# A decoder on one core: in the turn of the last FFN, VectorE takes one quarter of the first layer, the cross values are multiplied at the turn's beginning, and one norm is applied ahead of another's statistics

## The diff under test

It acts in turn 16, and has three parts.

1. The cross values of sequence 14 (`by_token(..., ctx, xwv)`) are multiplied at the beginning of the turn, into bank 5, in place of three of the eight `keep_clock` products, and no longer between the two layers of the FFN, in bank 6. Their rounding and their rest move to the front of the turn on ScalarE and VectorE as well, and TensorE waits for that rest before the scores.
2. The fourth quarter of the FFN's first layer is made by VectorE alone (bias and relu out of PSUM, rounding, rest), ahead of the rest of the third quarter; ScalarE does the third alone.
3. The norm of the FFN's sum is applied (`ln_apply(2, ...)` into `xn2`) before the statistics of the cross attention's sum (`ln_stats(3, ...)`), which it followed before.

```diff
--- before.py
+++ after.py
@@ -919,15 +919,16 @@
                     project(0, wq)
                 if b is not None:
                     pe.wait_ge(ctx_ready, b + 1)
-                    if not last_ffn:
-                        by_token(7, ctx, xwv).then_inc(v2_ps, 1)
+                    if last_ffn:
+                        pe.wait_ge(counts_ready, b - 1)
+                    by_token(5 if last_ffn else 7, ctx, xwv).then_inc(v2_ps, 1)
                     if last_cross:
                         pe.wait_ge(x2_ready, b)
                         keep_clock(2, 3)
                     elif not first(b):
                         pe.wait_ge(logit_ready, b)
                     if last_ffn:
-                        keep_clock(0, 8)
+                        keep_clock(0, 5)
                     pe.wait_ge(xn2_ready, b + 1)
                     turn_tiles(6, xn2).then_inc(xn2T_ps, 1)
                 if a is not None:
@@ -953,8 +954,7 @@
                     ffn_in(0, 2)
                     ffn_in(1, 3)
                 if b is not None:
-                    if not last_ffn:
-                        pe.wait_ge(v2_ready, b + 1)
+                    pe.wait_ge(v2_ready, b + 1)
                     if last_cross:
                         keep_clock(2, 3)
                     pe.wait_ge(qT_ready, b + 1)
@@ -989,8 +989,6 @@
                     keep_clock(2, 6)
                 if r is not None and not last_ffn and not last_cross:
                     count_choices()
-                if last_ffn:
-                    by_token(6, ctx, xwv).then_inc(v2_ps, 1)
                 def ffn_out(t, lo, hi):
                     for ff in range(lo, hi):
                         last = mm3(ps[:, 4, t * D:(t + 1) * D], fT, w2, cols(ff, t * P, P), cols(ff, 0, D),
@@ -1270,6 +1268,8 @@
                     act.wait_ge(v2_ps, seq + 1)
                     copy(v2[0], bank(bank_no)).then_inc(v2_hi, 1)
 
+                if last_ffn:
+                    values(b, 5)
                 if b is not None:
                     act.wait_ge(xn2T_ps, b + 1)
                     copy(xn2T[0], bank(6)).then_inc(xn2T_hi, 1)
@@ -1323,8 +1323,6 @@
 
                 if last_ffn:
                     hidden(2, 0)
-                    hidden(3, 1)
-                    values(b, 6)
                 else:
                     if f is not None:
                         hidden(2, 0)
@@ -1595,6 +1593,8 @@
 
                 if a is not None:
                     row_max(0)
+                if last_ffn:
+                    rest(v2[1], bank(5), v2[0], v2_hi, b + 1, v2_ready)
                 if f is not None:
                     ln_apply(1, f, lambda t: y[:, t, :], y, z_ready)
                 if b is not None:
@@ -1647,8 +1647,16 @@
                 if f is not None:
                     hidden(1)
                 if last_ffn:
+                    dve.wait_ge(w1_ps, (f + 1) * 4)
+                    dve.wait_ge(fT_ready, f * 4 + 2)
+                    for n in range(2):
+                        last = dve.tensor_scalar(relu[:, 1, n, :], bank(1)[:, n, :], b1_sb[:, 6 + n:7 + n], 0.0,
+                                                 ALU.add, ALU.max)
+                    then(last)
+                    then(dve.tensor_copy(fT[0][:, 6:8, :], relu[:, 1]))
+                    dve.tensor_tensor(fT[1][:, 6:8, :], relu[:, 1], fT[0][:, 6:8, :].bitcast(F32), ALU.subtract)\
+                        .then_inc(fT_ready, 1)
                     hidden(2)
-                    hidden(3)
                 if last_cross:
                     rest(prT[1], bank(7), prT[0], prT_hi, b + 1, prT_ready)
                 if r is not None:
@@ -1658,8 +1666,6 @@
                         dve.wait_ge(egap_ready, r)
                     dve.tensor_tensor(gap[:, :], best[:, 1, :], best[:, 0, :], ALU.subtract)\
                         .then_inc(gap_ready, 1)
-                if last_ffn:
-                    rest(v2[1], bank(6), v2[0], v2_hi, b + 1, v2_ready)
                 for g in (2, 3):
                     if f is not None and not last_ffn:
                         hidden(g)
@@ -1708,6 +1714,8 @@
                     for h in range(H):
                         dve.wait_ge(aT_ps, a * 4 + (h + 1))
                         dve.tensor_tensor(aT[:, h, :], ps[:, h, 0:ATW], mask[:, :], ALU.mult).then_inc(aT_ready, 1)
+                if last_ffn:
+                    ln_apply(2, f, lambda t: x_tile(f, t), xn2, xn2_ready)
                 if b is not None:
                     hold(dve, x2_ready, b + 1)
                     ln_stats(3, b, lambda t: x_tile(b, t))
@@ -1716,8 +1724,6 @@
                 if nxt is not None:
                     dve.wait_ge(xn_kept, nxt)
                     ln_apply(0, nxt, lambda t: x_tile(nxt, t), xn_next, xn_ready)
-                if last_ffn:
-                    ln_apply(2, f, lambda t: x_tile(f, t), xn2, xn2_ready)
                 for p in splits_of(i)[1:]:
                     for n in range(3):
                         part_rest(p, n)
```

## The program it belongs to

```python
# per layer of self attention (H = 4 heads of 64, M = 128 features, FF = 1024)
h = layernorm(batch + attn, gamma, beta)
out = jnp.maximum(h @ W1 + b1, 0.0) @ W2 + b2
# cross attention
q, k, v = image @ Wq.T + bq, text @ Wk.T + bk, text @ Wv.T + bv
attended = softmax(q @ k.T * D ** -0.5) @ v
# the whole
x = x + self_attention_and_ffn(layernorm(x))
x = x + cross_attention(layernorm(x), ctx)
x = x + mixture_of_experts(layernorm(x))
```

## Baseline

| what | value |
|---|---|
| median of 3 runs | 858.62 us (854.95 to 859.61) |
| the profiled execution | 857.89 us, span 856.1 us |
| PE busy | 809.0 us (94%) |
| DVE busy | 628.2 us (73%) |
| ACT busy | 434.6 us (51%) |
| POOL busy | 398.6 us (47%) |
| chain that ended last | PE 82%; DVE 7%; issue 4%; ACT 2%; DMA 2%; POOL 2% |

### Its profile

One profiled execution on the slowest core, in us unless ns is written; L12 is line 12 of the kernel. 1 busy time (PEld: TensorE's weight loads), 2 busy tenths in 40 slices (PEclk: granted clock), 3 DMA queues, 4 the chain that ended last, 5 costly groups with the idle time before them and its releaser, 6 DMA issues.

```text
span 856.1 us, 21015 instructions
## 1 busy us (share of the span) xinstructions
PE 809.0 (94%) x5921; PEld 762.4 (89%) x5922; DVE 628.2 (73%) x1770; ACT 434.6 (51%) x1184; POOL 398.6 (47%) x567
## 2 busy tenths in 40 slices
PE   6889999999999999999999999999989999999990
PEld 5878999998999999899999989999987799999990
DVE  4437788787898878889887888888666566666660
ACT  4244726445472644537264453726242376767660
POOL 3340323444335344433534443352444357677776
PEclk9889999999999999999999999999999999999995
DMA  9537782827457482745738274573499457777770
GB/s 277 186 111 271 264 288 78 306 83 266 151 196 252 133 302 82 271 157 190 256 129 306 80 270 160 187 267 117 170 425 345 118 104 128 122 125 124 125 102 7
DMA packets 105673, 161.19 MB, mean 188 GB/s; under 512 B 10672, under 2 KB 69616, under 8 KB 104752
## 3 DMA queue, kind: packets, MB, share of 16 engines
q1 hardware_dynamic: 79616, 115.62, 40.6%
q0 software_dynamic: 15792, 35.17, 16.9%
q10 hardware_dynamic: 10224, 9.89, 4.4%
HBM read 50.14 MB, written 112.47 MB: 190 GB/s over the span
## 4 chain that ended last, share of the span: by engine, by line
PE 82%; DVE 7%; issue 4%; ACT 2%; DMA 2%; POOL 2%; POOLq 0%; SPq 0%; DVEq 0%; another core or an unknown queue 0%; ACTq 0%
PE ps L795 70%; PE ps L806 5%; PE ps L1020 3%; PE ps L1118 2%; PE ps L1140 2%; DVE stat L1450 1%; DMA out<-narrow,sidx 1%; POOL out L786 1%; DVE fT_lo L1468 1%; DVE xn L1461 1%; DVE attnT_lo L1468 1%; DMA raw_wT<-in_omegaT 1%; POOL rstd L607 1%; ACT relu_v L1266 1%; ACT fT_hi L1265 0%
## 5 line engine op out<-in xcount | busy, mean ns | idle before, releaser
L786 POOL DMA_INDIRECT out<-narrow,sidx x79 | 122.4, 1550 | 55.3 <-DVE sidx L1846 18.5
L795 PE MATMUL ps<-w_hi,fT_hi 128*128 128x256 f32 x256 | 79.4, 310 | 1.5 <-DVE fT_lo L1468 1.4
L1191 ACT ACTIVATE xn3T<-ps 128x512 f32<-128x512 f32 x17 | 10.2, 598 | 135.4 <-issue 107.2
L1252 ACT ACTIVATE phi<-ps,nmax 128x128 f32<-128x128 f32 x256 | 73.1, 373 | 5.9 <-DVE nmax L1589 5.8
L795 PE MATMUL ps<-hT_hi,w_hi 128*128 128x256 f32 x256 | 73.1, 285 | 1.5 <-DVE hT_lo L1468 1.5
L795 PE MATMUL ps<-hT_hi,w_lo 128*128 128x256 f32 x256 | 72.4, 283 | 0.0
L795 PE MATMUL ps<-hT_lo,w_hi 128*128 128x256 f32 x256 | 72.4, 283 | 0.0
L795 PE MATMUL ps<-w_hi,fT_lo 128*128 128x256 f32 x256 | 72.2, 282 | 0.0
L795 PE MATMUL ps<-w_lo,fT_hi 128*128 128x256 f32 x256 | 72.1, 282 | 0.0
L605 POOL TENSOR_TENSOR veps<-mv,eps_ln 128x2 f32<-128x2 f32 x48 | 10.9, 227 | 129.4 <-DVE mv L1454 128.5
L1468 DVE TENSOR_TENSOR fT_lo<-relu_v,fT_hi 128x512 fp32r<-128x512 f32 x64 | 57.1, 891 | 18.2 <-ACT relu_v L1266 16.9
(11 more groups left out here) (300 smaller groups left out, 2881.4 us busy)
## 6 DMA issues: line engine op xcount, KB each, us to landing
expert_rows<-zero_rows SPq DMA_DIRECT2D x16, 4352.0 KB, 15.8
narrow<-expert_rows ACTq DMA_DIRECT2D x71, 136.0 KB
expert_up_hi<-X SPq DMA_DIRECT2D x16, 352.0 KB, 2.8
e_lo<-expert_up_lo POOLq DMA_DIRECT2D x2, 2816.0 KB, 13.8
e_hi<-expert_up_hi POOLq DMA_DIRECT2D x2, 2816.0 KB, 21.9
part_raw<-in_E SPq DMA_DIRECT2D x30, 176.0 KB
expert_up_lo<-part_raw SPq DMA_DIRECT2D x15, 352.0 KB, 3.1
X<-in_x SPq DMA_DIRECT2D x16, 256.0 KB
```

Source lines behind the costliest of these rows:

```text
L786: pool.indirect_dma_start(out_rows, bass.IndirectOffsetOnAxis(sidx[:, u:u + 1], 0), yg[:, u, :], None, bounds_check=NT * P - 1, oob_is_err ...
L795: return pe.matmul(out_, lhsT, rhs, start=start, stop=stop)
L1191: return act.activation(out_, in_, ACT.Copy)
L1252: last = act.activation(phi[:, g, h, :], ps[:, g, h * M:(h + 1) * M], ACT.Exp, bias=nmax[:, g, h:h + 1])
```

## Timing with the edit

About level: a run takes 0.48% more time than it did.

| | before | after |
|---|---|---|
| median | 858.44 us (33 runs) | 862.34 us (33 runs) |
| lowest to highest | 854.64 to 861.08 us | 858.23 to 866.92 us |
| span of the profiled execution | 856.1 us | 860.9 us |

The ratio is 1.0048, with a 95% interval of 1.0034 to 1.0061: the change makes the kernel slower by about 4 us. The new times also scatter more.

The account below looks back on a forecast made before the run. It took the once-run turn to hang on the fourth quarter's rest on VectorE, then the second norm's chain; -0.9 + 0.9 us gave about zero, so 858.2 us against 858.62, range 855.0 to 860.8 us.

Parts of the forecast that it names:

- the cross values, moved forward, cost nothing there: Front of the changed turn: they replace filler products of similar length, so the front keeps its time.
- bring TensorE to its wait sooner: Ahead of the FFN's second half: without twelve cross passes at 0.12 us, TensorE reaches the wait 1.44 us sooner.
- the fourth quarter on VectorE alone then decides: Ahead of the FFN's second half: VectorE's reads, copy and rest take some 2.2 us from 622.7, then the third quarter's rest.
- a rest stretched beside GpSimd's subtraction: VectorE, FFN's first layer: GpSimd's subtraction, about 0.8 us earlier, meets the rest again, which ends near 626.4 us.
- the norm put ahead delays the statistics, the root and the second norm: Third part, chain to xn3: applying xn2 first takes 0.7 to 0.9 us and delays them by as much.
- The sum: Changed turn: second half 0.9 us earlier, second norm 0.9 us later, about zero; a net of -1 to +1 us.
- The strongest way to a slower time: Changed turn: moved work collides more, second half no sooner, second norm 0.9 us late, later waits widen: 861.5 us.

Follow-up runs that it names:

- the first experiments: Full change with third part undone, 856.81 us; kernel before with third part alone, 858.51; full change with five useless products ahead of xn3, 857.25.

## Review

### Why the prediction was wrong

**The main cause.** The change makes the kernel slower by 0.48% (about 4 us) because it leaves TensorE idle for 2.2 us twice within 12 us, and with both waits there its clock falls more often, or for longer, from 2.4 to 1.2 GHz (in stretches of 3.4 or 6.8 us). The first wait stands ahead of the second half of the FFN's second layer, the other ahead of the turning of `xn3`, the norm behind the cross attention of sequence 14, called the second norm here. What was moved costs next to nothing by itself: the second half starts 0.66 us sooner, and the second norm comes 0.77 us later after it. The numbers that show it: filling the wait ahead of the second norm with five products of no use took the full change from 1.0048 of the kernel before to 1.0001 (857.25 us), filling it in part with three to 1.0011 (858.54 us), and filling only the other wait to 1.0008 (857.88 us; the full change stood at 1.0042 beside these last two), although no useful work started sooner by any of them.

**What the prediction had right.** It said that the cross values, moved forward, cost nothing there (VectorE makes the rest of the FFN's input 6.24 us into the turn in both traces) and bring TensorE to its wait sooner (by 1.5 us; 1.44 were reckoned); that the fourth quarter on VectorE alone then decides, with a rest stretched beside GpSimd's subtraction as before (1.67 us measured, 1.70 before); that the norm put ahead delays the statistics, the root and the second norm; and that the two cancel. The sum was -0.9 + 0.9 us; the traces show -0.66 and +0.77, so +0.1 us. VectorE needed 4.0 us from the quarter's first instruction to the end of the third quarter's rest, where 3.7 were reckoned: 0.88 us for the reads, 0.80 for the copy and 0.68 for one rest, 2.36 in place of about 2.2, and 1.67 for the stretched rest in place of about 1.6. The stretched one was the fourth quarter's own and not the third's; GpSimd's subtraction lay 1.25 us earlier in the turn than before, where about 0.8 was reckoned.

**The step that failed.** The sum moved the end points of waits and took TensorE's speed as given. That TensorE reaches its wait 1.44 us sooner was read as harmless; it turns a wait of 1.37 us into one of 2.23 us. The norm put ahead of the statistics opens the other from 0.86 to 2.20 us, since `xn2` is turned 1.2 us sooner in the turn and `xn3` 0.1 us later. The change adds no products of no use in either. The term put at nothing is what falls of the clock cost: 1.55 us behind the second norm in the trace after, 3.2 us there in another execution of the same kernel, which lost 2.25 us more behind a later wait of 1.33 us that the change left as it was. The kernel before has falls too (0.66 us in its trace), so the change is in how much they cost on average. The mean granted clock of the whole span, 0.977 in the median of the changed kernel's runs against 0.982 for those of the kernel before that ran beside the experiments, gives the size: 0.005 of 860 us is 4.3 us of full-speed time lost, where the medians differ by 3.9. The strongest way to a slower time had "later waits widen" and 861.5 us in it, but for another reason, work that collides, and as an unlikely case; the range ended at 860.8 us.

**What the runs say about each part.** Without the norm's move, and with all the rest, the kernel took 856.81 us (ratio 0.9996); with the norm's move alone 858.51 us (1.0012); with both 861.31 us when run again (1.0042) and 862.34 us in the main measurement (1.0048). Neither part is measurably slower alone. Together they are.

**What stays open.** That both waits are needed for the full loss is shown by the times; why is not shown. Nor is all of it settled by the clock: each run's span times its mean granted clock, which takes the time lost at the lower level out, is 841.0 us in the median of the changed kernel's runs against 839.8 us in those of the kernel before beside the first experiments, and 839.6 against 839.9 us when the change was run again. So some 1 us of the main measurement may have another source, such as the late turns told of below. In the eight traces all falls lie in the first 50 us, between 624 and 666 us, or in the last 20 us. A wait of 2.2 us ahead of the second norm was followed by a fall in both traces of the full change and in neither of the two traces in which the wait ahead of the second half was at most 1.36 us; the wait of 2.23 us ahead of the second half was followed by a fall in three of five traces. The Trainium skill (TensorE: Matmul & The Clock Gate, "Part 1: The HAM clock gate") says that this gate sets one of two levels by how busy TensorE has lately been, and that the same kernel shows different counts of slow matmuls at its start from run to run. The traces show the two levels, and a like scatter in the middle of a kernel: the same program lost 1.55 us there in one execution and 5.4 us in another.

### What to carry to other kernels

Where work is moved off or ahead of a wait of TensorE, add up not only when the wait ends but how long it has become, and try products of no use in it if another long wait is near; three to five of them were worth 3 to 4 us here, more than what was moved. Where one engine feeds two consumers in turn, putting the first result ahead helps only if the consumer can go on with it alone: here TensorE turned `xn3` before it used `xn2`. And a cost that comes and goes from one execution to the next shows in the scatter and the mean granted clock of many runs, not in one pair of traces.

### What the runs showed of the hardware

A pair of traces can mislead by something else than the clock as well. In the loop's turns, the same code in every kernel, ScalarE starts `attnT_hi` after an idle time of either about 0.7 or about 1.4 us, seldom anything else. The same turn before and after the change, on ScalarE's timeline:

```profile
269.09 0.60 ACT L1191 ACTIVATE attnT_hi<-ps 128x512 fp32r<-128x512 f32 x1 [0.72 <-PE ps L806]
```

```profile
268.85 0.60 ACT L1189 ACTIVATE attnT_hi<-ps 128x512 fp32r<-128x512 f32 x1 [1.45 <-PE ps L806]
```

The late start makes a turn 37.9 us instead of 37.2. It came in 3 turns in the trace before, 9 in the one after, 7 with the norm's move alone, 5 in the full change again, and 3 or 4 in the others; it fits that the traced execution after, 1.63 us ahead of the other at about 200 us, was 2.45 us behind it when the changed turn began, and with one trace of each kernel it follows no part of the change that can be made out. What makes ScalarE late there is open. In the two turns shown it starts 1.08 and 1.81 us after TensorE begins the turning that it waits for, which itself is not later.
